# Attention with both groups of heads side by side on TensorE and in one VectorE instruction, staged by kind of softmax

## The diff under test

Scores of both groups are now made by two matmuls with 64 rows each, in the upper and the lower half of PE's rows (`tile_position`), each into a bank of its own of a two-bank PSUM tile; there are two such tiles, used in turn by three units in each batch (blocks 6 and 7; 4, 5, 0 and 1; 2 and 3). The packing of q and k is by head in order, and one `q_diag` serves both groups. DVE reads maxima and turns blocks of both groups in one instruction. `weigh` is split by softmax (`weigh_att`, `weigh_geo`) instead of by group, the last geo part of a batch is turned and weighed in the next round of the loop, and the output is turned, divided and mixed a round later. The product of `coef` and the sum of both softmaxes go to POOL, `wo` is one matrix, and `v_out` goes: the values and the mixed output use the two halves of `k_wide`. The starting memsets come after the first rope products. In the last stage, a partition's four rows are now neighbours in memory for the reads of `choice_rows` and the writes of `out`.

Added and kept lines of the core; a line of "..." stands where lines are left out, among them all that are taken away, which the kernel above shows.

```diff
+    f["own_scaled"] = SCALE0 * ((p // DH0 % PER)[:, None] == np.arange(PER)[None, :])
...
+    b["spread_bf"] = (p % (2 * SLOT) < SLOT)[:, None] & (slot[:, None] == slot[None, :])
...
+UNITS = (((6, 0, 256), (7, 256, 256)), ((4, 0, 192), (5, 192, 192), (0, 384, 64), (1, 448, 64)), ((2, 0, 128), (3, 128, 128)))
+TURNS = ((6, 0), (4, 1), (0, 1), (2, 2))
+TURNED_BEFORE = (1, 3, 4)
...
+NU = len(UNITS)
...
+        scaled = s.sb("scaled", [128, PAIRS * 2, KB, DH0])
...
+        score = [s.ps(f"score{i}", (128, GROUPS, 2 * T)) for i in range(2)]
+        q_rows_ps, k_wide_ps = (s.ps(name) for name in ("q_rows", "k_wide"))
+        O = s.ps("out", (128, PAIRS, 2 * T))
...
+        def unit(b, u):
+            at = NU * b + u
+            return score[at % 2], by_slot[at % 2], at // 2
...
+                pe.wait_ge(k.v_turned, b)
+                if b > 2:
+                    pe.wait_ge(k.gated, b - 2)
...
+            def front_v(b):
+                pe.wait_ge(k.kp_copied, b + 1)
+                project(k_wide_ps[:, 0:T], 4, b).then_inc(k.v_made, 1)
+
+            def scores(b, par, u):
+                S, by, turn = unit(b, u)
+                pe.wait_ge(k.q_diag, b + 1)
                 pe.wait_ge(k.k_ready, b + 1)
...
+                pe.wait_ge(by.att_exp, turn)
+                odd = UNITS[u][1::2]
+                for n, c, size in odd:
+                    for gr in both:
+                        rows = slice(HALF * gr, HALF * gr + HALF)
+                        two = S[:, gr, c - size:c + size].rearrange("p (n j) -> p n j", n=2)
+                        nc.tensor.matmul(two[:, :, size - 2 * SLOT:size], g.t("spread_bf")[rows, :],
+                                         g.t("mask_pair")[rows, :].rearrange("p (n j) -> p n j", n=2),
+                                         start=n == odd[0][0], stop=False, skip_group_check=True, tile_position=(HALF * gr, 0))
+                for n, c, size in UNITS[u]:
+                    for gr in both:
+                        rows = slice(HALF * gr, HALF * gr + HALF)
                         seen = SLOT * (n + 1) if n in TRIMMED else size
...
+                        last = nc.tensor.matmul(S[:, gr, c:c + seen], q_diag[rows, par, n], kk[rows, par, 0:seen],
+                                                start=False, stop=n == UNITS[u][-1][0], skip_group_check=True,
+                                                tile_position=(HALF * gr, 0))
+                last.then_inc(by.scored, 1)
+
+            def weigh(kind):
                 for n in range(KB):
                     for pair in range(PAIRS):
                         rows = slice(HALF * pair, HALF * pair + HALF)
...
+                        for gr in both:
+                            last = nc.tensor.matmul(O[HALF * gr:HALF * gr + HALF, pair, kind * T + SLOT * n:kind * T + T],
                                                     v_diag[rows, gr, n], turned[rows, kind, gr, n * T + SLOT * n:(n + 1) * T],
...
+                                                    start=n == 0, stop=n == KB - 1, tile_position=(HALF * pair, HALF * gr))
+                return last
+
+            def weigh_att(b):
+                pe.wait_ge(k.v_diag, GROUPS * (b + 1))
+                pe.wait_ge(k.out_turned, b)
+                pe.wait_ge(k.att_turned, len(TURNS) * (b + 1))
+                weigh(0).then_inc(k.att_weighed, 1)
+
+            def weigh_geo(b):
+                pe.wait_ge(k.geo_turned, b + 1)
+                weigh(1).then_inc(k.geo_weighed, 1)
             def mix(b):
                 pe.wait_ge(k.v_turned, min(b + 2, B))
...
+                pe.wait_ge(k.mixed_turned, b + 1)
+                nc.tensor.matmul(k_wide_ps[:, T:2 * T], wo[:, :], ao[:, :], start=True, stop=True).then_inc(k.out_made, 1)
             front_qk(0)
+            pe.wait_ge(k.cleared, 4)
+            pe.wait_ge(k.ones, PER)
+            front_geo(0, 0)
             front_v(0)
...
             scores(0, 0, 0)
+            scores(0, 0, 1)
             for b in range(B):
                 par = b % 2
...
+                more = b + 1 < B
+                if more:
                     front_qk(b + 1)
...
+                if b > 0:
+                    weigh_geo(b - 1)
+                scores(b, par, 2)
+                if more:
                     front_geo(b + 1, 1 - par)
...
+                weigh_att(b)
+                if more:
+                    front_v(b + 1)
+                    scores(b + 1, 1 - par, 0)
+                    scores(b + 1, 1 - par, 1)
                 if b > 0:
                     mix(b - 1)
...
+            weigh_geo(B - 1)
             mix(B - 1)
...
+            def own_exps(b, par):
+                act.wait_ge(k.geo_own, 3 * (b + 1))
+                act.wait_ge(k.geo_turned, b)
+                nc.scalar.activation(p_geo[:, :, :].rearrange("p g (n i) -> p g n i", i=PITCH)[:, :, :, 0:SLOT], geo_own[:, par], ACT.Exp)\
+                    .then_inc(k.own_exp, 1)
+
+            def geo_exps(b, par, pair):
                 act.wait_ge(k.geo_cols, b + 1)
                 act.wait_ge(k.kp_copied, b + 1)
...
+                for n in (2 * pair, 2 * pair + 1):
+                    if n > 0:
+                        for gr in both:
+                            last = nc.scalar.activation(p_geo[:, gr, n * T:n * T + SLOT * n],
+                                                        kp_wide[:, par, gr, 0:n, :].rearrange("p n i -> p (n i)"), ACT.Exp,
+                                                        scale=geo_cols[:, par, n, gr:gr + 1],
+                                                        bias=geo_cols[:, par, n, BOUND + 2 * gr:BOUND + 2 * gr + 1])
+                last.then_inc(k.geo_exp, 1)
+
+            def att_exps(b, u):
+                S, by, turn = unit(b, u)
+                if b > 0:
+                    act.wait_ge(k.att_turned, len(TURNS) * (b - 1) + TURNED_BEFORE[u])
+                act.wait_ge(by.max_read, turn + 1)
+                for n, c, _ in UNITS[u]:
+                    for gr in both:
+                        last = nc.scalar.activation(p_att[:, gr, PAIR_OFF[n]:PAIR_OFF[n] + SLOT * (n + 1)],
+                                                    S[:, gr, c:c + SLOT * (n + 1)], ACT.Exp, bias=mx[:, gr, n:n + 1])
+                last.then_inc(by.att_exp, 1)
...
+                nc.scalar.activation(gated[:, :], k_wide_ps[:, T:2 * T], ACT.Copy, scale=g.mod[:, 0, 2, bass.ds(b, 1)])\
                     .then_inc(k.gated, 1)
             front(0, 0)
             for b in range(B):
                 par = b % 2
...
+                for u in range(NU):
+                    att_exps(b, u)
+                own_exps(b, par)
                 geo_exps(b, par, 0)
...
                 if b + 1 < B:
                     front(b + 1, 1 - par)
+                geo_exps(b, par, 1)
+                geo_exps(b, par, 2)
                 if b > 0:
                     gate(b - 1)
+                geo_exps(b, par, 3)
...
+                nc.vector.transpose(v_rows[:, :, :, :].rearrange("p n g d -> p (n g d)"), k_wide_ps[:, 0:T]).then_inc(k.v_turned, 1)
...
+            def read_max(b, u):
+                S, by, turn = unit(b, u)
+                dve.wait_ge(by.scored, turn + 1)
+                for n, c, size in UNITS[u][0::2]:
+                    last = nc.vector.tensor_reduce(mx[:, :, n:n + 2], S[:, :, c:c + 2 * size].rearrange("p g (n j) -> p g n j", n=2),
+                                                   AX.X, ALU.max, negate=True)
+                last.then_inc(by.max_read, 1)
+
+            def by_key(kind, n):
+                keys = turned[:, kind].rearrange("p g (j q) -> p g j q", q=T)
+                return keys[:, :, 0:n + 2, SLOT * n:SLOT * n + 2 * SLOT].rearrange("p g j (n i) -> p g n j i", n=2)
+
+            def turn_att(b, n, u):
+                _, by, turn = unit(b, u)
+                dve.wait_ge(by.att_exp, turn + 1)
+                dve.wait_ge(k.att_weighed, b)
+                nc.vector.transpose(by_key(0, n), p_att[:, :, PAIR_OFF[n]:PAIR_OFF[n + 2]]
+                                    .rearrange("p g (n j i) -> p g n j i", n=2, i=SLOT)).then_inc(k.att_turned, 1)
+
+            def turn_geo(b, pair):
+                n = 2 * pair
+                dve.wait_ge(k.own_exp, b + 1)
+                dve.wait_ge(k.geo_exp, KB // 2 * b + pair + 1)
+                dve.wait_ge(k.geo_weighed, b)
+                return nc.vector.transpose(by_key(1, n), p_geo[:, :, n * T:(n + 2) * T]
+                                           .rearrange("p g (n j i) -> p g n j i", n=2, i=SLOT)[:, :, :, 0:n + 2, :])
             def turn_out(b):
...
+                dve.wait_ge(k.combined, b)
+                dve.wait_ge(k.geo_weighed, b + 1)
                 nc.vector.transpose(oT[:, :].rearrange("p o n i -> p (o n i)"), O[:, :, :].rearrange("p o t -> p (o t)"))\
                     .then_inc(k.out_turned, 1)
...
+            def reciprocals(b):
                 dve.wait_ge(k.out_turned, b + 1)
...
```

(164 more changed lines are left out.)

189 lines of the change are left out of this document (29 added, 160 removed).

## The computation

```python
q, k, v = heads(xn @ Wq.T), heads(xn @ Wk.T), heads(xn @ Wv.T)   # 8 heads, 256 tokens, 16 channels
q, k = rope(q), rope(k)
attn = softmax(where(causal, q @ k.T * scale, -inf))
out = attn @ v
qp = einsum('bhtd,hd->bht', q[..., :3], head_dirs)
kp = einsum('bhtd,hd->bht', k[..., :3], head_dirs)
geo_attn = softmax(where(causal, qp[..., :, None] * kp[..., None, :], -inf))
geo_out = geo_attn @ v
out = out + head_scales * (geo_out - out)
x = x + gate * (merge_heads(out) @ Wo.T)
```

## Baseline

| what | before |
|---|---|
| median of three runs | 2166.02 us |
| profiled execution: its time, and the span on the core | 2164.14 us, 2161.3 us |
| busy over the whole span: PE, DVE, ACT, POOL | 1707.3, 1612.1, 1338.0, 1163.4 us |
| attention, 150 to 450 us, where line 774 (once in a batch) runs 19 times | 15.8 us a batch |
| there, one batch: 8 maxima (L735), 8 turns of each softmax (L747, L756) | 62.1, 62.8 and 62.5 us for 19 batches |
| `coef` product (L774) and `turn_mixed` (L781) on DVE, mean | 805 and 686 ns |
| second `q_diag` (L813), mean of one | 1930 ns |
| scores (L573, 16 matrices), PE, 19 batches | 104.1 us |
| `front_geo`, 313.88 to 316.11 us on PE (L548, L551, L553) | 2.23 us |
| `front_v` on PE (L527) / `gate` on ACT (L661) / `add` on POOL (L857) | 0.70 / 0.47 / 0.73 us |
| last stage: copies into `comb_rows`, mean packet (8.39 MB in 16896); rate | 497 bytes; 345 GB/s in most slices |

### Its profile

The page is one execution under the profiler, slowest core; times in us unless marked ns, Lnnn a source line. Parts: engine busy times, 40 slices in busy tenths (PEclk is TensorE's granted clock), DMA queues, the critical chain, the costliest instruction groups (busy, mean ns, idle before and its releaser), DMA issues. The chain is left out here.

```text
span 2161.3 us, 44204 instructions
## 1 busy us (share of the span) xinstructions
PE 1707.3 (79%) x13783; PEld 1350.7 (62%) x13783; DVE 1612.1 (75%) x4636; ACT 1338.0 (62%) x3234; POOL 1163.4 (54%) x1240
## 2 busy tenths in 40 slices
PE   5589999999966655939996677777778833999994
PEld 4478788888843442425663455555557733999993
DVE  7689999999966882438986899999957741555554
ACT  4467777777745993218883688888736622555551
POOL 3177778778730004841334588888835774444440
PEclk8699999999986756969997899999976756999996
DMA  3000000000022112342100000000041111222218
GB/s 116 14 2 2 2 2 2 2 2 2 2 106 80 37 37 57 47 106 74 59 20 0 1 1 1 1 1 1 1 172 35 51 61 56 66 67 64 65 49 237
DMA packets 103364, 92.08 MB, mean 43 GB/s; under 512 B 11696, under 2 KB 93616, under 8 KB 102432
## 3 DMA queue, kind: packets, MB, share of 16 engines
q1 hardware_dynamic: 80128, 62.84, 9.5%
q0 software_dynamic: 14560, 22.24, 3.9%
q10 hardware_dynamic: 8448, 4.20, 0.7%
HBM read 46.32 MB, written 42.91 MB: 41 GB/s over the span
## 5 line engine op out<-in xcount | busy, mean ns | idle before, releaser
L2263 POOL TENSOR_TENSOR delta_A<-delta_A,delta_sW 128x256 f32<-128x256 f32 x256 | 193.5, 756 | 79.1 <-ACT delta_sW L2110 53.0
L2033 PE MATMUL delta_u<-delta_m,tables_sb 128*128 128x256 f32 x512 | 166.5, 407 | 82.1 <-DVE delta_m L2183 82.1
L2883 POOL DMA_INDIRECT choice_rows<-ffn_y,ffn_xg x135 | 129.4, 959 | 169.9 <-DVE ffn_y L2990 166.4
L645 ACT ACTIVATE attn_p_att<-attn_score,attn_mx 128x224 f32<-128x224 f32 (+7 forms) x512 | 146.1, 397 | 107.3 <-DVE attn_mx L735 107.3
L630 ACT ACTIVATE attn_p_geo<-attn_kp_wide,attn_geo_cols 128x32 f32<-128x32 f32 (+6 forms) x448 | 179.5, 502 | 0.0
L2110 ACT ACTIVATE delta_sW<-delta_W,tables_sb 128x256 f32<-128x256 f32 x256 | 126.7, 505 | 79.7 <-DVE delta_W L2205 75.7
L573 PE MATMUL attn_score<-attn_k,attn_q_diag 128*128 128x64 f32 (+5 forms) x1024 | 175.4, 314 | 0.0
L2033 PEld LDWEIGHTS delta_u<-delta_m,tables_sb 128*128 128x128 f32 x512 | 87.1, 190 | 132.8 <-DVE delta_m L2183 126.1
L2029 PE MATMUL delta_u<-delta_v_own,tables_sb 128*128 128x256 f32 x512 | 153.6, 382 | 8.7 <-DVE xnT L2170 8.7
L587 PE MATMUL attn_out<-attn_turned,attn_v_diag 64*64 64x256 f32 (+7 forms) x4096 | 142.4, 288 | 14.6 <-DVE attn_turned L756 12.0
L573 PEld LDWEIGHTS attn_score<-attn_k,attn_q_diag 128*128 128x128 f32 x1024 | 147.5, 191 | 7.2
(11 more groups left out here) (399 smaller groups left out, 4914.6 us busy)
## 6 DMA issues: line engine op xcount, KB each, us to landing
ffn_xg<-rows SPq DMA_DIRECT2D x135, 66.0 KB, 1.9
acc<-route_zero SPq DMA_DIRECT2D x10, 832.0 KB
comb_rows<-choice_rows SPq DMA_DIRECT2D x32, 256.0 KB
rows<-route_rows SPq DMA_DIRECT2D x8, 640.0 KB, 3.4
load_rows<-in_x SPq DMA_DIRECT2D x16, 256.0 KB, 3.9
bT<-acc SPq DMA_DIRECT2D x16, 256.0 KB, 4.2
qT<-acc SPq DMA_DIRECT2D x16, 256.0 KB, 4.8
x_kept<-xT SPq DMA_DIRECT2D x16, 256.0 KB, 2.1
```

The costliest lines, as they stand in the source:

```text
L645: last = nc.scalar.activation(p_att[:, gr, PAIR_OFF[n]:PAIR_OFF[n] + SLOT * (n + 1)], score[at][:, c:c + SLOT * (n + 1)], ACT.Exp, bias=mx ...
L2033: nc.tensor.matmul(corrections(h, pp % 2), g.t("same_head"), m1[:, h].rearrange("p t d b -> p (t d b)"), start=False, stop=True).then_inc( ...
L2263: nc.gpsimd.tensor_tensor(A[:, t % 8], A[:, (t - 1) % 8], sW[:, t % RING], ALU.add).then_inc(k.A, 1)
L2883: nc.gpsimd.indirect_dma_start(g.choice_rows, bass.IndirectOffsetOnAxis(xg[:, n % RING, D:D + 1].bitcast(U32), 0), y[:, n % RING, :], None ...
```

## Expected

A ring of waits through each attention batch was to set 16.4 us against 15.8: 19 us more over 32 batches, less 5 us in the last stage and 2 us for memsets, giving 2178 us, range 2112 to 2208 us.

## Measured

New time over old: 1.0368, so slower.

The kernel with the change takes 2245.91 us (median of 8 runs), the kernel before 2166.09 us in the same comparison: ratio 1.0368, with a 95% interval of 1.035 to 1.0387. It is 80 us slower. The profiled execution has a span of 2238.9 us, against 2161.3 us.

What follows compares the result with a forecast made beforehand.

Steps and rivals of the forecast that it cites:

- the ring of waits: Attention: a ring closed through each batch sets about 16.4 us, 0.6 us more in each of 32 batches; slower 0.59.
- the busy time: Attention: by engine load alone the period could fall to 14 us a batch, from 15.8 us.
- The lengths of PE's links: Attention: PE's pieces priced at lengths from the profile before, such as front_geo 2.23 us and weigh_att 2.23 us.
- What the change was to relieve: Attention: PE, busy 96%, should save about 2.8 us a batch; DVE, also busy 96%, 2 us in all.
- The last stage, 5 us: Last stage: DMA packets four times as long, from about 500 bytes, should gain 5 us.
- The later memsets, 2 us saved: Start of the kernel: putting the memsets later should gain 2 us.

## Review

### Why the prediction was right about the ring of waits and wrong about the lengths on it

**The main cause.** The kernel became 80 us slower for two reasons on one path. The new order makes a ring of waits of 16.6 us a batch, where the kernel before, with its two fullest engines 96% busy, took 15.6 to 15.8 us. And TensorE, which waits twice for about 2 us in each round of that ring, was granted a mean clock of 0.87 in place of 1.00, which stretched the mean round to 18.25 us. With eight useless matmuls added to each batch in those two waits, and nothing else changed, the clock was 1.00, the period 16.62 us, and the kernel took 2186.7 us in place of 2245.9: the clock is the larger part, 59 us by these medians. In the profiled executions the last gate of attention came 88 us later than before: 55 us by the clock (31 periods at 1.76 us), 27 us by the ring at full clock and 6 us by a later start; about 10 us came back in the rest of the program.

**Slower, because a ring closes through the batch: right.** The prediction added up the links of one round, from one batch's last geo turn to the next one's, to 16.4 us at the lengths that the trace before showed. At full clock it measured 16.62 us. It did not follow the busy time, by which it held 14 us a batch possible (its own terms give 13.2 us on VectorE). Cutting the ring at one place confirms it: with the gate put behind the last exponentials on ScalarE some periods fell to 15.27 us, and with the clock held at 1.00 by added matmuls nearly all did.

**The lengths of PE's links: this is the step that failed.** About 10 of the 16.4 us were TensorE instructions, at lengths from a stretch where TensorE was 96% busy and its clock 1.00. The forecast itself left TensorE idle for some 4 us of each 16.4 us (96% of 15.8 us, less the 2.8 us that it was to save, is 12.4 us of work), and never asked what that does to the clock. In the trace after, the granted clock was 0.53 from 308.66 to 312.20 us, which is near the lower of the two levels, 1.2 of 2.4 GHz; before it TensorE had waited 1.95 us for the turned blocks and 2.21 us for the queries. There front_geo took 3.59 us in place of 2.23. On average the low clock added 18.25 - 16.49 = 1.76 us to a batch (both as means from the first gate to the last), in a sum that had allowed nothing for it. So the forecast of 2178 us was 68 us short; with the clock held by the added matmuls the kernel's 2186.7 us are 9 us from it.

The Trainium skill, "TensorE: Matmul & The Clock Gate", section "HAM oscillation — how this bites in real kernels", tells of a matmul kernel whose TensorE waits for a transfer in each round and starts each round throttled again. The trace agrees in kind, with waits for other engines: from 200 to 500 us every period was between 17.4 and 19.8 us, where with the waits filled it was 16.62.

**A second ring, left out.** The attention product also waits until the output of the batch before has been turned, behind four turns on VectorE. With the queries' sums put ahead of the spread of the values on GpSimd, front_geo came 2.2 us earlier, and the period still did not go under 16.56 us, with TensorE waiting up to 2.3 us for that turn. It did not move the result, since it is as long as the first, but the prediction's ring was not the only one.

**What the change was to relieve: right, and it paid nothing as ordered.** The scores of both groups take on TensorE what those of one took (1.03 us for the first unit). At full clock a batch's score products took 2.9 us (52.3 us for 18 batches, waits filled) in place of 5.5, so 2.6 us went where 2.8 were forecast for TensorE. VectorE went from about 15.1 to 13.6 us busy in a batch, 1.5 us less where 2 were forecast. The Trainium skill, "TensorEngine Tiling (Array Packing)", section "Theoretical Speedup", gives up to 2 times for a contraction of 64 rows. The 1.03 us for both groups together agree with it. The relief shows once the ring is cut and the clock held: with the gate behind the last exponentials and four matmuls added to one wait, the period was 15.27 us and the kernel took 2145.2 us, 0.8% faster than before the change.

**The last stage, 5 us: right in size.** It took 32.8 us in place of 38.5, with packets of 1821 bytes (8.39 MB in 4608) in place of 497. VectorE waited 2.5 us in it for copies, before 12.4 us. No run changes the packets alone. Between attention and that stage the profiled execution was 4.5 us shorter than before; the four later runs, with the same program there, took from 4.7 us less to 3.9 us more than before, so that difference says nothing.

**The later memsets, 2 us saved: wrong in sign.** The first rope product came 3.5 us earlier, but the first `front_geo` then waited 10.6 us for the memsets, and the first gate came 6.3 us later than before. This is read from the trace; no run puts the memsets back.

### What to carry to other kernels

When a change takes load off two full engines, look for the longest closed ring of waits in the new order before counting the gain: follow each engine's fixed order from one instruction back to the same one a round later, and list every wait of each instruction on it, also those that were never last before. If TensorE gets waits on that ring, price its instructions at the lower clock too (here 3.59 us in place of 2.23 for one link), and test it by putting useless matmuls in the waits: this kernel got 59 us faster by added work, with the clock going from 0.87 to 1.00. To cut a ring, look for an instruction that stands in an engine's order ahead of work that doesn't need it: moving the gate took the period at full clock from 16.62 to 15.27 us.

### What was not expected of the hardware

- The granted clock did not follow TensorE's busy share. It was 0.87 with TensorE busy 79% of the stretch from 150 to 450 us (the change as it is), 0.96 with 76% (queries' sums first), 0.91 with 83% (gate last), 1.00 with 94% and 97% (waits filled). A stretched matmul counts as busy for longer, so these are not shares of work. Where the idle time lies may matter; these runs don't show how.
- In the last stage the gating on VectorE now reads and writes in runs of 64 and with a stride of four elements in one operand, for the same 128x256 elements; one took 665 ns in place of 477. VectorE is now busy 28.9 of this stage's 32.8 us (before 23.7 of 38.5) and in most rounds follows on itself without a wait, so the slower gating probably takes back a part of what the copies gained. No run tests that.
